# Two gated layers on one core: layer 1's projections in column halves, a new order of a pair's steps, and a last pair that is cut into parts

## The chip, the core and the metric

The kernel runs on one core of one Trainium2 chip. The metric is the device time of one execution in microseconds (us), taken as the median of several executions; the profile is one more execution with its own time. The engines are TensorE (PE: matrix products into PSUM; its weight loads are PEld), VectorE (DVE), ScalarE (ACT), GpSimd (POOL) and SyncE (SP, which issues the transfers). Each engine works through its own program in order and waits on semaphores that other engines raise. PSUM has eight banks of 512 fp32 columns on 128 partitions.

## The reference

Two layers, each with attention `s` and a gate `g`, on an input of 4 batches x 1024 tokens x 128 channels. The change is in the attention of layer 1: 8 heads of 64, causal, positions added to queries and keys.

```
xn = layernorm(x)
q, k, v = split(reshape(xn @ Wqkv.T, (B, T, 8, 192)))
q, k = q + pe, k + pe
scores = where(causal, (q @ k.T) / sqrt(64), -inf)
attn = softmax(scores) @ v
s = reshape(attn, (B, T, 512)) @ Wo.T
x = x + s * silu(g)
```

## The kernel before

Layer 0 and the mixture of experts of layer 1 come first. The expert loop runs over 64 steps (16 experts x 4 blocks of 512 tokens) and also does the first projections of the attention on its way: 8 value projections for batch 0 (`VALUES_AT`) and the 4 query and key projections of the first pair (`ASKED_AT`).

The attention then runs in a hand-written order over 16 pairs of heads (`PAIRS`; pair k has batch k // 4). A pair has two halves of 512 queries and 12 blocks (`STEPS`) of 128 keys: 4 in the first half, 8 in the second, with 512 to 128 columns by the causal border. While pair k is worked on, pair k+1 is prepared. The steps, with the engine and the line in the profile:

- `project` (PE, L1780): queries or keys of the next pair into bank 7, three f16 products of 512 columns with 128x128 weights. `add_positions` (DVE, L1321) takes them from there, `leading` (ACT, L847) and `lesser_rows` (POOL, L579) split them into two f16 parts. Bank 7 is single, so each `project` waits for the `add_positions` of the one before.
- `project_values1` (PE, L1769): one block of values into bank 6, three products of the same shape; `copy_values1` (ACT, L837) takes it.
- `scores1` (PE, L1807 and L1812): scores of the next pair in 12 pieces into banks 0 and 1, one piece at a time. `maxima1` (DVE, L1331) reduces each to row maxima; the next piece waits for that. After the last one, L1334 takes a minimum of two parts. `turn_maxima1` (PE, L1822) turns the maxima, `max_rows1` (ACT, L856) copies them.
- `turned_scores1` (PE, L1846, L1849, L1854): the transposed scores of block s into banks 2 and 3, with 64 rows of the array for each of the two heads. `exp1` (ACT, L969) writes the exponentials into a ring of 6 buffers; the next block waits for it.
- `products1` (PE, L1987): exponentials times values, fp32, 64 columns of the array for each head. `sum_step1` (POOL, L595, L597, L600) adds the exponentials up over the blocks of a half, `add_keys1` (PE, L1996) sums over keys with a matrix of ones into bank 6, `invert1` (DVE, L1366) takes the reciprocal, `output1` (DVE, L1374) multiplies.
- `project_output1` (PE, L2006) after every fourth pair, in two halves of 16 fp32 products with the whole array (two passes each); `add_gated1` (DVE, L1383 and L1386) multiplies by the gate and adds to x; SP stores a batch of 512 KB (L432) after both halves.

In this text T0 to T11 are a pair's `turned_scores1`, P0 to P11 its `products1`, S0 to S11 the `scores1` of the next pair, Z the two `add_keys1`. The profile writes the part of the array that a product uses ahead of its shape: 64*128 is half the rows, 128*64 half the columns, 128*128 the whole.

Of the kernel before, what the change touches and what calls it, by code (L numbers as in the profile page):

```python
# [11 lines left out]
P = 128  # L12
# [5 lines left out]
def gated_layers(nc, x_in, w_q, w_k, w_v, w_o, w_kgen, b_kgen, w_conv, b_conv,  # L18
# [30 lines left out]
    with ctx:  # L49
# [322 lines left out]
        def _(sp):  # L372
# [57 lines left out]
            for b in range(B):  # L430
                sp.wait_ge(x1_ready, (b + 1) * 2)
                sp.dma_start(out[b].rearrange("(t p) c -> p t c", p=P),  # L432
                             x_sb[:, b * T:(b + 1) * T, :]).then_inc(stored, 16)
            sp.wait_ge(stored, 16 * B)

        @block.gpsimd
        def _(pool):
# [165 lines left out]
            for k in range(PAIRS):  # L603
                sum_step1(k, 0)
                sum_step1(k, 1)
                sum_step1(k, 2)
                if k + 1 < PAIRS:
                    lesser_rows(k + 1, 0, 0)
                    lesser_rows(k + 1, 1, 0)
                    lesser_rows(k + 1, 0, 1)  # L610
                sum_step1(k, 3)
                sum_step1(k, 5)
                if k + 1 < PAIRS:
                    lesser_rows(k + 1, 1, 1)
# [4 lines left out]
                sum_step1(k, 10)  # L619
                sum_step1(k, 11)  # L620

        @block.scalar
        def _(act):
# [334 lines left out]
            def exp1(k, s):  # L958

                half, blk, c0 = place_of(s)  # L960
                i = k * STEPS + s
                if i == 0:
                    act.wait_ge(down_psum, T * E1)
                act.wait_ge(st_psum1, i + 1)
                if i >= RING:
                    act.wait_ge(pv1_psum, i - RING + 1)
                    old, s_old = (i - RING) // STEPS, (i - RING) % STEPS
                    act.wait_ge(sum1_step, sum_count(old, s_old + (1 if s_old in (0, HALF) else 0)))
                nc.scalar.activation(ring[s % RING][:, :, c0:BANK], ps[:, 2:4, c0:BANK], ACT.Exp, scale=SCALE).then_inc(e_ready1, 1)  # L969

            for k in range(PAIRS):
                exp1(k, 0)
                exp1(k, 1)
                if k + 1 < PAIRS:
                    leading(k + 1, 0, 0)
                    leading(k + 1, 1, 0)
                exp1(k, 2)
# [9 lines left out]
                exp1(k, 6)  # L987
                if k + 4 < PAIRS:
                    copy_values1(2 * k + 8)
                exp1(k, 7)  # L990
                exp1(k, 8)
                exp1(k, 9)
                if k + 1 < PAIRS:
                    max_rows1(k + 1, 0)
                exp1(k, 10)
                exp1(k, 11)
                if k + 1 < PAIRS:
                    max_rows1(k + 1, 1)
                if k + 4 < PAIRS:
                    copy_values1(2 * k + 9)  # L1000

        @block.vector
        def _(dve):
# [373 lines left out]
            def add_gated1(b, half):  # L1377

                n = 2 * b + half
                tiles = slice(n * HALF, (n + 1) * HALF)  # L1380
                dve.wait_ge(gate1_ready, 1)
                dve.wait_ge(y1_psum, n + 1)
                nc.vector.tensor_tensor(gate1[:, tiles, :], ps[:, 6, :].rearrange("p (t c) -> p t c", c=C),  # L1383
                                        gate1[:, tiles, :], ALU.mult).then_inc(prod1_ready, 1)
                dve.wait_ge(prod1_ready, n + 1)
                nc.vector.tensor_tensor(x_sb[:, tiles, :], x_sb[:, tiles, :], gate1[:, tiles, :], ALU.add).then_inc(x1_ready, 1)  # L1386

            for k in range(PAIRS + 1):
                if k + 1 < PAIRS:
                    add_positions(k + 1, 0, 0)  # L1390
                    add_positions(k + 1, 1, 0)
                if k:
                    invert1(k - 1, 1)
# [4 lines left out]
                if k:  # L1398
                    output1(k - 1, 1)
                if k + 1 < PAIRS:  # L1400
                    maxima1(k + 1, 2)
                    add_positions(k + 1, 1, 1)
                if k and k % 4 == 0:
                    add_gated1(k // 4 - 1, 1)
                if k + 1 < PAIRS:
                    maxima1(k + 1, 3)
                    maxima1(k + 1, 4)
# [11 lines left out]
                if k % 4 == 3:  # L1419
                    add_gated1(k // 4, 0)  # L1420
                if k + 1 < PAIRS:
                    maxima1(k + 1, 10)
                    maxima1(k + 1, 11)

        @block.tensor
        def _(pe):
# [330 lines left out]
            def project_values1(n, bank):  # L1757
# [9 lines left out]
                for i, (a, c) in enumerate(((0, 0), (1, 0), (0, 1))):  # L1767
                    wv = qkv_halves[:, c, :].rearrange("p (i f) -> p i f", i=4)[:, :, 2 * P:3 * P]
                    last = nc.tensor.matmul(ps[:, bank, :], x_halves[b][:, a, t * P:(t + 1) * P], wv, start=(i == 0), stop=(i == 2))  # L1769
# [3 lines left out]
            def project(k, w, half):  # L1773
# [53 lines left out]
            def turned_scores1(k, s):  # L1827
# [9 lines left out]
                if k or s:  # L1837
# [6 lines left out]
                for x, y in ((k1, q1), (k1, q2nd), (k2nd, q1)):  # L1844
                    for m in range(2):
                        nc.tensor.matmul(ps[:, 2 + m, c0:BANK], x[rows_of[m], keys], y[rows_of[m], queries], start=(x is k1 and y is q1),  # L1846
                                         stop=False)
                for m in range(2):
                    last = nc.tensor.matmul(ps[:, 2 + m, c0:BANK], even_share[rows_of[m], :], max_rows2[k % 2][rows_of[m], queries],  # L1849
                                            start=False, stop=not diagonal)  # L1850
                if diagonal:
                    for r in range(2):
                        for m in range(2):
                            last = nc.tensor.matmul(ps[:, 2 + m, c0 + r * D:c0 + (r + 1) * D], mask_block(mask_qk, swapped_qk, m, r),  # L1854
# [136 lines left out]
            def add_keys1(k, half):  # L1991

                pe.wait_ge(sum1_step, sum_count(k, STEPS - 1 if half else HALF - 1))
                bank6_free()
                for m in range(2):
                    last = nc.tensor.matmul(ps[m * D:(m + 1) * D, 6, :], ones_half, sums1[half][:, m, :], start=True, stop=True)  # L1996
# [3 lines left out]
            def project_output1(b, half):  # L2000

                pe.wait_ge(att1_ready, 2 * (4 * b + 3) + half + 1)
                bank6_free()
                for t in range(half * HALF, (half + 1) * HALF):
                    for f in range(4):
                        last = nc.tensor.matmul(ps[:, 6, t % HALF * C:(t % HALF + 1) * C], att1[(4 * b + f) % 6][:, t * P:(t + 1) * P],  # L2006
# [5 lines left out]
            for k in range(PAIRS + 1):  # L2012
# [4 lines left out]
                if k:  # L2017
                    add_keys1(k - 1, 1)
                if k + 1 < PAIRS:
                    project(k + 1, 1, 0)  # L2020
                if k < PAIRS:
                    turned_scores1(k, 1)
                if k:
                    products1(k - 1, 11)
                if k < PAIRS:
                    products1(k, 0)
                if k + 1 < PAIRS:
                    project(k + 1, 0, 1)
                if k < PAIRS:
                    turned_scores1(k, 2)  # L2030
                if k + 1 < PAIRS:
                    scores1(k + 1, 0)
                if k < PAIRS:
# [5 lines left out]
                if k + 1 < PAIRS:  # L2039
                    project(k + 1, 1, 1)  # L2040
                    scores1(k + 1, 2)
                if k and k % 4 == 0:
                    project_output1(k // 4 - 1, 1)
                if k < PAIRS:
                    turned_scores1(k, 4)
                    products1(k, 2)
                if k + 1 < PAIRS:
                    scores1(k + 1, 3)
                if k < PAIRS:
                    products1(k, 3)  # L2050
# [3 lines left out]
                if k < PAIRS:  # L2054
                    add_keys1(k, 0)
                    products1(k, 4)
                    products1(k, 5)
                    turned_scores1(k, 6)
                if k + 1 < PAIRS:
                    scores1(k + 1, 5)  # L2060
                    turn_maxima1(k + 1, 0)
                if k + 4 < PAIRS:
                    project_values1(2 * k + 8, 6)
                if k + 1 < PAIRS:
                    scores1(k + 1, 6)
                if k < PAIRS:
                    turned_scores1(k, 7)
                    products1(k, 6)
                if k + 1 < PAIRS:
                    scores1(k + 1, 7)  # L2070
# [4 lines left out]
                if k < PAIRS:  # L2075
                    products1(k, 7)
                    turned_scores1(k, 9)
                if k + 1 < PAIRS:
                    scores1(k + 1, 9)
                if k % 4 == 3:  # L2080
                    project_output1(k // 4, 0)
                if k < PAIRS:
                    products1(k, 8)
                if k + 1 < PAIRS:
                    scores1(k + 1, 10)
                if k < PAIRS:
                    turned_scores1(k, 10)
                    products1(k, 9)
                if k + 1 < PAIRS:
                    scores1(k + 1, 11)  # L2090
                if k < PAIRS:
                    turned_scores1(k, 11)
                    products1(k, 10)
                if k + 4 < PAIRS:
                    project_values1(2 * k + 9, 6)
                if k + 1 < PAIRS:
# [33 lines left out]
```

## Time and profile before

| what | us |
|---|---|
| median of 3 runs (lowest, highest) | 2498.78 (2492.98, 2500.79) |
| the profiled execution's own time | 2495.93 |
| its span, first to last instruction | 2494.2 |
| PE busy | 2373.2 (95%) |
| DVE busy | 2085.4 (84%) |
| ACT busy | 1635.7 (66%) |
| POOL busy | 1588.6 (64%) |

The span is what the rows show; what lies around it (1.73 us) is the same for every kernel of this kind. Start times are from the start of the span. A product's row on PE lasts longer than it holds the array, since products are pipelined: the next one starts before the row ends. What counts there is the distance between starts.

### The profile page before, as it was taken

The numbers are of one execution on the slowest core, as the hardware profiler recorded it, in microseconds if no ns is written. First come the engines' busy times: TensorE is split into PE (matmuls) and PEld (weight loads), VectorE is DVE, ScalarE is ACT, GpSimd is POOL, SyncE is SP. The second block draws the span as 40 slices with busy tenths as digits, with TensorE's granted clock in tenths as the row PEclk, the third lists the DMA queues.
The fourth block names the chain that finished last, engine by engine and source line by source line (L and its number), as shares of the span: only waits on it lengthen the run. The fifth ranks groups of instructions, "written<-read, shape, count | busy, mean of one in ns | idle before, by whom it ended". The sixth has DMA issues, their size and how long they took to land.

```text
span 2494.2 us, 47898 instructions
## 1 busy us (share of the span) xinstructions
PE 2373.2 (95%) x17448; PEld 1051.3 (42%) x17448; DVE 2085.4 (84%) x2418; ACT 1635.7 (66%) x3041; POOL 1588.6 (64%) x1321
## 2 busy tenths in 40 slices
PE   6889999999999999999999999799999999999997
PEld 3333333333333333333333333566677534343443
DVE  5499999899999999999999998788789866767674
ACT  5577677776667767677766676687888744444442
POOL 1178888778888778887778888421000176766665
PEclk9999999999999999999999999899999999999999
DMA  4000000000000000000000000200000000000000
GB/s 107 0 1 1 1 1 1 1 1 1 1 1 1 1 1 1 1 1 1 1 1 1 1 1 1 69 2 10 2 2 2 2 1 4 8 1 10 1 10 9
DMA packets 29357, 16.55 MB, mean 7 GB/s; under 512 B 8648, under 2 KB 28232, under 8 KB 29128
## 3 DMA queue, kind: packets, MB, share of 16 engines
q1 hardware_dynamic: 29128, 13.49, 2.1%
q8 instruction: 144, 2.36, 0.4%
q14 instruction: 85, 0.70, 0.1%
HBM read 11.39 MB, written 2.10 MB: 5 GB/s over the span
## 4 chain that ended last, share of the span: by engine, by line
PE 76%; DVE 15%; issue 4%; ACT 4%; DMA 0%; POOL 0%; SPq 0%; POOLq 0%; ACTq 0%; DVEq 0%
PE ps L1633 15%; PE ps L1594 8%; PE ps L1595 7%; PE ps L1571 5%; DVE negm L1099 5%; PE ps L1987 5%; PE ps L1846 4%; DVE big L1113 4%; PE ps L1610 2%; PE ps L1696 2%; PE ps L1807 2%; PE ps L1698 2%; PE ps L1697 2%; PE ps L1557 2%; PE ps L1780 2%
## 5 line engine op out<-in xcount | busy, mean ns | idle before, releaser
L489 POOL TENSOR_TENSOR att_t<-att_t,big 128x512 f32<-128x512 f32 x640 | 823.7, 1287 | 80.2 <-ACT big L741 7.8
L741 ACT ACTIVATE big<-ps 128x512 f32<-128x512 f32 x1024 | 575.9, 595 | 319.2 <-PE ps L1595 314.2
L1099 DVE TENSOR_REDUCE negm<-ps 128x16 f32<-128x1024 f32 x512 | 616.9, 1205 | 73.2 <-PE ps L1572 72.6
L1113 DVE TENSOR_TENSOR big<-big,ps 128x1024 f32<-128x1024 f32 x512 | 608.6, 1210 | 3.4 <-PE ps L1620 3.0
L1633 PE MATMUL ps<-big 128*64 128x512 f32 x2048 | 525.7, 614 | 0.0
L1594 PE MATMUL ps<-qhi,kst 128*128 128x512 f16 x1024 | 394.0, 385 | 9.9 <-ACT big L741 9.0
L1595 PE MATMUL ps<-q,kst 128*128 128x512 f16 x1024 | 389.7, 381 | 0.0
L489 POOL TENSOR_TENSOR att_t<-big 128x512 f32<-128x512 f32 x128 | 161.9, 1265 | 187.6 <-PE ps L1610 133.3
L1331 DVE TENSOR_REDUCE neg<-ps 128x2 bf16<-128x1024 f32 (+1 forms) x192 | 181.9, 947 | 78.8 <-PE ps L1812 39.1
L1571 PE MATMUL ps<-kst,qhi 64*128 64x512 f16 x512 | 198.7, 388 | 26.2 <-DVE negm L1099 25.4
L969 ACT ACTIVATE vbd<-ps 128x1024 f32<-128x1024 f32 (+3 forms) x128 | 107.2, 838 | 163.0 <-PE ps L1854 102.6
L1594 PEld LDWEIGHTS ps<-qhi,kst 128*128 128x128 f16 x1024 | 99.6, 97 | 249.7 <-issue 153.5
L1696 PE MATMUL ps<-vbd,big 128*128 128x128 f16 x1024 | 182.3, 222 | 21.8 <-DVE big L1286 21.7
L600 POOL TENSOR_TENSOR att_t<-att_t,vbd 128x1024 f32<-128x1024 f32 (+1 forms) x96 | 173.9, 1812 | 35.2 <-ACT vbd L969 30.2
L733 ACT ACTIVATE q<-ps 32x128 f16<-32x128 f32 x512 | 137.0, 268 | 90.3 <-PE ps L1582 85.8
L1633 PEld LDWEIGHTS ps<-big 128*64 128x64 f32 x2048 | 113.8, 136 | 189.2 <-issue 163.2
L471 POOL TENSOR_TENSOR q<-big,qhi 64x512 f16<-64x512 f32 x128 | 147.3, 1151 | 68.9 <-ACT qhi L723 68.9
L1698 PE MATMUL ps<-vbd,big 128*128 128x128 f16 x1024 | 182.2, 222 | 0.0
L1697 PE MATMUL ps<-big 128*128 128x128 f16 x1024 | 182.2, 222 | 0.0
L1305 DVE SCALAR_TENSOR_TENSOR big<-ps,att_t,big 128x128 f32<-128x128 f32 x508 | 142.6, 343 | 41.4 <-PE ps L1698 41.3
L822 ACT ACTIVATE big<-ps,b_sb 128x512 f32<-128x512 f32 x256 | 161.9, 683 | 15.6 <-DVE big L1286 14.1
L1286 DVE TENSOR_TENSOR big<-big 128x1024 f16<-128x1024 f32 x128 | 160.2, 1252 | 13.8 <-ACT big L829 13.0
(238 smaller groups left out, 4345.9 us busy)
## 6 DMA issues: line engine op xcount, KB each, us to landing
x_sb<-in_L_attn_hidden_states SPq DMA_DIRECT2D x4, 512.0 KB, 4.8
big<-in_L_ffn_W SPq DMA_DIRECT2D x8, 256.0 KB, 2.8
big<-in_L_ffn_w SPq DMA_DIRECT2D x4, 512.0 KB, 5.4
big<-in_L_ffn_w SPq DMA_DIRECT2D x8, 256.0 KB, 6.2
out_x<-x_sb SPq DMA_DIRECT2D x4, 512.0 KB, 3.2
big<-in_L_attn_Wqkv SPq DMA_DIRECT2D x1, 768.0 KB, 7.9
big<-in_L_attn_w_q SPq DMA_DIRECT2D x1, 512.0 KB, 5.5
big<-in_L_attn_w_o SPq DMA_DIRECT2D x1, 512.0 KB, 6.6
```

Source lines behind the costliest of these rows:

```text
L489: last = nc.gpsimd.tensor_tensor(w, e[:, 0] if u == 1 else w, e[:, u], ALU.add)
L741: nc.scalar.activation(weights_of(h)[:, u, :], ps[:, 2 + u % 2, :], ACT.Exp).then_inc(e_ready, 1)
L1099: nc.vector.tensor_reduce(negm[h % 2][:, t, 0:16], s_ps.rearrange("p (u c r) -> p c u r", u=U, c=NCH), mybir.AxisListType.XY, ALU.max, neg ...
L1113: nc.vector.tensor_tensor(e, e, ps[:, 5, :].unsqueeze(1).to_broadcast([P, 2, BANK]), ALU.mult).then_inc(p_ready, 1)
L1331: nc.vector.tensor_reduce(neg1[t // HALF + part][:, t % HALF, :], tiles, AX, ALU.max, negate=True).then_inc(s1_max, 1)
L1571: nc.tensor.matmul(ps[:, 0, :], qhi[i][near(g), tile], kst[near(g), g, 0:BANK], start=True, stop=True)
L1594: nc.tensor.matmul(dst, kst[:, g, u * P:(u + 1) * P], qhi[i][:, cols], start=True, stop=False)
L1595: nc.tensor.matmul(dst, kst2[:, g, u * P:(u + 1) * P], q2[i][:, cols], start=False, stop=True).then_inc(st_psum, 1)
L1633: last = nc.tensor.matmul(ps[m * D:(m + 1) * D, 4, :], V[:, g, u, :], weights_of(2 * k + m)[:, u, :], start=(u == 0), stop=(u == U - 1))
L1696: nc.tensor.matmul(dst, hi, w_hi, start=(f == 0), stop=False)
L1697: nc.tensor.matmul(dst, hi, w_lo, start=False, stop=False)
L1698: last = nc.tensor.matmul(dst, lo, w_hi, start=False, stop=(f == F1 // P - 1))
```

## The change

Column halves: `project` and `project_values1` issue six products instead of three, each with 64 of the 128 weight columns, the two of a couple into partitions 0 to 63 and 64 to 127 of the same bank. This also holds for the 12 projections in the expert loop.

Order: on PE, ACT, DVE and POOL the steps of a pair stand in another order. On PE, P11 of the pair before moves ahead of T1, S0 ahead of the third projection, S3 ahead of P2, P3 to P5 behind S5, the turned maxima and the two value projections go later, the first half of the output projection goes behind T10. On POOL the first two `lesser_rows` stand ahead of the pair's sums; on ACT the first two `leading` stand ahead of exp 1.

Last pair: its odd blocks use banks 0 and 1 (`bank_of`), so a block waits for the exp two before it. Blocks 10 and 11 aren't summed by POOL any more: `add_keys1` adds them straight from the ring, with four more products. The reciprocal and the product behind it run in two parts of 256 columns (`last_output`). Both halves of the last output projection come at the end, into banks 0 and 1. Each half of a batch is stored on its own (8 transfers of 256 KB).

```diff
+        def bank_of(k, s):
+            return 0 if k == PAIRS - 1 and s % 2 else 2
...
+            for n in range(2 * B):
+                b, half = n // 2, n % 2
+                sp.wait_ge(x1_ready, n + 1)
...
+            def last_output():
+                dve.wait_ge(z1_psum, 2 * PAIRS)
+                dve.wait_ge(att1_ready, 2 * PAIRS - 1)
+                for i in range(2):
+                    cols = slice(i * BANK // 2, (i + 1) * BANK // 2)
+                    nc.vector.reciprocal(zinv1[:, cols], ps[:, 6, cols]).then_inc(z1inv_ready, 1)
...
                 for i, (c, a) in enumerate(((0, 0), (0, 1), (1, 0))):
-                    last = nc.tensor.matmul(ps[:, 7, :], qkv_halves[:, c, c0:c0 + P],
-                                            x_halves[k // 4][:, a, half * BANK:(half + 1) * BANK], start=(i == 0), stop=(i == 2))
+                    for m in range(2):
+                        last = nc.tensor.matmul(ps[rows_of[m], 7, :], qkv_halves[:, c, c0 + m * D:c0 + (m + 1) * D],
+                                                x_halves[k // 4][:, a, half * BANK:(half + 1) * BANK], start=(i == 0), stop=(i == 2))
...
+                if k == PAIRS - 1 and s == 1:
+                    pe.wait_ge(s1_max, PAIRS * (SPLITS + 1))
+                elif k == PAIRS - 1 and s:
+                    pe.wait_ge(e_ready1, k * STEPS + s - 1)
+                elif k or s:
                     pe.wait_ge(e_ready1, k * STEPS + s)
...
+                tail = (STEPS - 2, STEPS - 1) if k == PAIRS - 1 and half else ()
+                pe.wait_ge(sum1_step, sum_count(k, STEPS - 1 - len(tail) if half else HALF - 1))
...
+                for s in tail:
+                    pe.wait_ge(e_ready1, k * STEPS + s + 1)
...
+                    if end and half and t >= HALF + 2:
+                        pe.wait_ge(att1_ready, 2 * PAIRS + 1)
```

PE at the start of a pair in the middle of the loop, before: the end of T0, two projections with Z between them, and the start of T1.

```order
L1854 MATMUL ps<-ident_h,wt 128x64 x2
L1854 MATMUL ps<-ident_h,mask_qk 128x64
L1780 MATMUL ps<-xnt,wt 128x512 x3
L1996 MATMUL ps<-att_t,wq_dup 64x512 x2
L1780 MATMUL ps<-xnt,wt 128x512 x3
L1846 MATMUL ps<-qhi,kst 128x384 x2
```

The same place after the change (L1805 is the projection, L2027 Z, L2017 a product, L1876 to L1884 a transposed score):

```order
L1884 MATMUL ps<-ident_h,wt 128x64 x2
L1884 MATMUL ps<-ident_h,mask_qk 128x64
L1805 MATMUL ps<-xnt,wt 64x512 x6
L2027 MATMUL ps<-att_t,wq_dup 64x512 x2
L1805 MATMUL ps<-xnt,wt 64x512 x6
L2017 MATMUL ps<-big 64x128 x2
L1876 MATMUL ps<-qhi,kst 128x384 x2
```

The projections now write 64 partitions at a time, as Z and the products do, and P11 of the pair before follows them directly.

PE in the middle of such a pair, before, from Z's products P4 and P5 on: T6, S5, the turned maxima, a value projection, S6, and the start of T7.

```order
L1987 MATMUL ps<-big 64x512 x4
L1846 MATMUL ps<-qhi,kst 128x512 x2
L1846 MATMUL ps<-q,kst 128x512 x2
L1846 MATMUL ps<-qhi,kst 128x512 x2
L1849 MATMUL ps<-wt 128x512 x2
L1807 MATMUL ps<-kst,qhi 128x128 x2
L1812 MATMUL ps<-ident_h,mask_kq 128x64
L1812 MATMUL ps<-ident_h,wt 128x64 x2
L1812 MATMUL ps<-ident_h,mask_kq 128x64
L1822 MATMUL ps<-ident_h,neg_0 64x128 x8
L1769 MATMUL ps<-wt,xnt 128x512 x3
L1807 MATMUL ps<-kst,qhi 128x512 x2
```

After, from S5 on: P3 to P5, T7, S6, P6, the turned maxima and S7 (L1832 and L1837 are the scores, L1847 the turned maxima).

```order
L1832 MATMUL ps<-kst,qhi 128x128 x2
L1837 MATMUL ps<-ident_h,mask_kq 128x64
L1837 MATMUL ps<-ident_h,wt 128x64 x2
L1837 MATMUL ps<-ident_h,mask_kq 128x64
L2017 MATMUL ps<-vbd,big 64x128 x2
L2017 MATMUL ps<-big 64x512 x4
L1876 MATMUL ps<-qhi,kst 128x512 x2
L1876 MATMUL ps<-q,kst 128x512 x2
L1876 MATMUL ps<-qhi,kst 128x512 x2
L1879 MATMUL ps<-wt 128x512 x2
L1832 MATMUL ps<-kst,qhi 128x512 x2
L2017 MATMUL ps<-vbd,big 64x512 x2
```

S6 no longer stands behind the turned maxima and the value projection; T7 and the three products stand ahead of it instead.

DVE at the end of the program, before: output, gate and sum of the first half, then reciprocal, output, gate and sum of the second.

```order
L1366 RECIPROCAL wk_dup<-ps 128x512
L1374 TENSOR_TENSOR big<-ps,wk_dup 128x512
L1383 TENSOR_TENSOR big<-ps,big 128x512
L1386 TENSOR_TENSOR x_sb<-x_sb,big 128x512
L1366 RECIPROCAL wk_dup<-ps 128x512
L1374 TENSOR_TENSOR big<-ps,wk_dup 128x512
L1383 TENSOR_TENSOR big<-ps,big 128x512
L1386 TENSOR_TENSOR x_sb<-x_sb,big 128x512
```

After:

```order
L1373 RECIPROCAL wk_dup<-ps 128x512
L1381 TENSOR_TENSOR big<-ps,wk_dup 128x512
L1401 RECIPROCAL wk_dup<-ps 128x256
L1404 TENSOR_TENSOR big<-ps,wk_dup 128x256
L1401 RECIPROCAL wk_dup<-ps 128x256
L1404 TENSOR_TENSOR big<-ps,wk_dup 128x256
L1390 TENSOR_TENSOR big<-ps,big 128x512
L1393 TENSOR_TENSOR x_sb<-x_sb,big 128x512
L1390 TENSOR_TENSOR big<-ps,big 128x512
L1393 TENSOR_TENSOR x_sb<-x_sb,big 128x512
```

The first half's gate and sum went behind the second half's reciprocal, which is in two parts.

## Rows read from the trace of the kernel before

**Rows 1.** Stretches: length, PE, PEld, DVE, ACT, POOL busy (count), PEclk, DMA.

```profile
1880.00:1940.00 60.00, 60.00 (x679) 42.17 (x677) 54.05 (x116) 48.34 (x66) 0.00 (x0) 1.00 0.01 2
...
2010.00:2450.00 440.00, 424.55 (x4020) 184.29 (x4016) 310.53 (x306) 191.45 (x275) 305.89 (x211) 1.00 0.02 5
...
1997.00:2003.00 6.00, 6.00 (x34) 1.77 (x32) 0.88 (x2) 1.43 (x2) 4.23 (x2) 0.55 0.00 0
...
2479.00:2494.00 15.00, 6.04 (x38) 5.53 (x34) 5.43 (x4) 0.00 (x0) 0.00 (x0) 0.77 0.12 35
```

**Rows 2.** Timeline of PE, start of pair 6: start, length, instruction, count.

```profile
2166.78 0.41 PE L1822 MATMUL ps<-ident_h,neg 128*64 128x128 bf16 x8
2167.12 0.39 PE L1846 MATMUL ps<-qhi,kst 64*128 64x512 f16 x2
...
2168.15 0.82 PE L1780 MATMUL ps<-xnt,wt 128*128 128x512 f16 x3
2168.90 1.08 PE L1996 MATMUL ps<-att_t,wq_dup 128*64 128x512 f32 x4
2169.92 0.82 PE L1780 MATMUL ps<-xnt,wt 128*128 128x512 f16 x3
```

**Rows 3.** Timeline of DVE over pair 6: the chain from positions to maxima.

```profile
2170.78 0.69 DVE L1321 TENSOR_TENSOR hcur_odd<-ps,vcur 128x512 f32<-128x512 f32 x1 [1.07 <-PE ps L1780]
2171.38 3.35 DVE L1366 RECIPROCAL wk_dup<-ps 128x512 f32<-128x512 f32 x1
2174.65 0.36 DVE L1331 TENSOR_REDUCE neg<-ps 128x2 bf16<-128x256 f32 x1
...
2181.67 3.35 DVE L1366 RECIPROCAL wk_dup<-ps 128x512 f32<-128x512 f32 x1
...
2186.29 1.23 DVE L1331 TENSOR_REDUCE neg<-ps 128x2 bf16<-128x1024 f32 x1 [0.99 <-PE ps L1807]
...
2196.41 0.17 DVE L1334 TENSOR_TENSOR neg<-neg,neg 128x8 bf16<-128x8 bf16 x1
```

**Rows 4.** Timeline of PE, same pair: S1, value projection, S6, turned maxima.

```profile
2175.15 0.29 PE L1807 MATMUL ps<-kst,qhi 64*128 64x256 f16 x2
...
2185.12 0.81 PE L1769 MATMUL ps<-wt,xnt 128*128 128x512 f16 x3 [0.47 <-issue]
2185.86 0.39 PE L1807 MATMUL ps<-kst,qhi 64*128 64x512 f16 x2
...
2196.66 0.41 PE L1822 MATMUL ps<-ident_h,neg 128*64 128x128 bf16 x8
```

**Rows 5.** Timeline of PE, pair 0: T7 after the gate on ACT.

```profile
1996.52 0.61 PE L1846 MATMUL ps<-qhi,kst 64*128 64x512 f16 x2 [2.17 <-ACT vbd L969]
```

**Rows 6.** Timeline of the last pair and the end.

```profile
2449.93 0.39 PE L1846 MATMUL ps<-qhi,kst 64*128 64x512 f16 x2
...
2464.64 9.32 POOL L600 TENSOR_TENSOR att_t<-att_t,vbd 128x1024 f32<-128x1024 f32 x4 [1.28 <-ACT vbd L969]
...
2465.70 1.02 ACT L969 ACTIVATE vbd<-ps 128x1024 f32<-128x1024 f32 x1 [1.13 <-PE ps L1849]
...
2469.81 3.84 PE L2006 MATMUL ps<-wt,big 128*128 128x128 f32 x32
...
2478.16 1.08 PE L1996 MATMUL ps<-att_t,wq_dup 128*64 128x512 f32 x4 [1.14 <-POOL att_t L600]
...
2479.29 3.36 DVE L1366 RECIPROCAL wk_dup<-ps 128x512 f32<-128x512 f32 x1 [4.12 <-PE ps L1996]
...
2483.43 5.58 PE L2006 MATMUL ps<-wt,big 128*128 128x128 f32 x32 [3.97 <-DVE big L1374]
2489.11 0.69 DVE L1383 TENSOR_TENSOR big<-ps,big 128x512 f32<-128x512 f32 x1 [5.74 <-PE ps L2006]
...
2490.56 0.37 SPq L432 DMA_DIRECT2D out_x<-x_sb  x1
```

**Rows 7.** DMA issues on the page: size, median time to landing.

```profile
out_x<-x_sb SPq DMA_DIRECT2D x4, 512.0 KB, 3.2
```

More of the change, by code:

```diff
@@ L429, in _ @@
             sp.dma_start(pos2[D:P, :], pos_t).then_inc(pos_loaded, 16)
[L430 to L434, printed above, removed]
+            for n in range(2 * B):
+                b, half = n // 2, n % 2
+                sp.wait_ge(x1_ready, n + 1)
+                sp.dma_start(out[b].rearrange("(t p) c -> p t c", p=P)[:, half * HALF:(half + 1) * HALF, :],
+                             x_sb[:, n * HALF:(n + 1) * HALF, :]).then_inc(stored, 16)
+            sp.wait_ge(stored, 16 * 2 * B)
         @block.gpsimd
@@ L603, in _ @@
             for k in range(PAIRS):
+                if k + 1 < PAIRS:
+                    lesser_rows(k + 1, 0, 0)
+                    lesser_rows(k + 1, 1, 0)
                 sum_step1(k, 0)
@@ L613, in _ @@
                 if k + 1 < PAIRS:
+                    lesser_rows(k + 1, 0, 1)
                     lesser_rows(k + 1, 1, 1)
@@ L1418, in _ @@
                     maxima1(k + 1, 9)
-                if k % 4 == 3:
+                    maxima1(k + 1, 10)
+                if k % 4 == 3 and k + 1 < PAIRS:
                     add_gated1(k // 4, 0)
                 if k + 1 < PAIRS:
-                    maxima1(k + 1, 10)
                     maxima1(k + 1, 11)
@@ L1768, in project_values1 @@
                     wv = qkv_halves[:, c, :].rearrange("p (i f) -> p i f", i=4)[:, :, 2 * P:3 * P]
-                    last = nc.tensor.matmul(ps[:, bank, :], x_halves[b][:, a, t * P:(t + 1) * P], wv, start=(i == 0), stop=(i == 2))
+                    for m in range(2):
+                        last = nc.tensor.matmul(ps[rows_of[m], bank, :], x_halves[b][:, a, t * P + m * D:t * P + (m + 1) * D], wv,
+                                                start=(i == 0), stop=(i == 2))
                 last.then_inc(v1_psum, 1)
@@ L1779, in project @@
                 for i, (c, a) in enumerate(((0, 0), (0, 1), (1, 0))):
[L1780 to L1781 removed]
+                    for m in range(2):
+                        last = nc.tensor.matmul(ps[rows_of[m], 7, :], qkv_halves[:, c, c0 + m * D:c0 + (m + 1) * D],
+                                                x_halves[k // 4][:, a, half * BANK:(half + 1) * BANK], start=(i == 0), stop=(i == 2))
                 last.then_inc(qk_psum, 1)
@@ L1845, in turned_scores1 @@
                     for m in range(2):
-                        nc.tensor.matmul(ps[:, 2 + m, c0:BANK], x[rows_of[m], keys], y[rows_of[m], queries], start=(x is k1 and y is q1),
+                        nc.tensor.matmul(ps[:, bank + m, c0:BANK], x[rows_of[m], keys], y[rows_of[m], queries], start=(x is k1 and y is q1),
                                          stop=False)
                 for m in range(2):
-                    last = nc.tensor.matmul(ps[:, 2 + m, c0:BANK], even_share[rows_of[m], :], max_rows2[k % 2][rows_of[m], queries],
+                    last = nc.tensor.matmul(ps[:, bank + m, c0:BANK], even_share[rows_of[m], :], max_rows2[k % 2][rows_of[m], queries],
                                             start=False, stop=not diagonal)
@@ L1991, in add_keys1 @@
             def add_keys1(k, half):
-                pe.wait_ge(sum1_step, sum_count(k, STEPS - 1 if half else HALF - 1))
+                tail = (STEPS - 2, STEPS - 1) if k == PAIRS - 1 and half else ()
+                pe.wait_ge(sum1_step, sum_count(k, STEPS - 1 - len(tail) if half else HALF - 1))
                 bank6_free()
                 for m in range(2):
-                    last = nc.tensor.matmul(ps[m * D:(m + 1) * D, 6, :], ones_half, sums1[half][:, m, :], start=True, stop=True)
+                    last = nc.tensor.matmul(ps[m * D:(m + 1) * D, 6, :], ones_half, sums1[half][:, m, :], start=True, stop=not tail)
+                for s in tail:
+                    pe.wait_ge(e_ready1, k * STEPS + s + 1)
+                    c0 = place_of(s)[2]
+                    for m in range(2):
+                        last = nc.tensor.matmul(ps[m * D:(m + 1) * D, 6, c0:BANK], ones_half, ring[s % RING][:, m, c0:BANK],
+                                                start=False, stop=(s == STEPS - 1))
                 last.then_inc(z1_psum, 1)
@@ L2000, in project_output1 @@
             def project_output1(b, half):
-                pe.wait_ge(att1_ready, 2 * (4 * b + 3) + half + 1)
-                bank6_free()
+                end = b == B - 1
+                if end:
+                    pe.wait_ge(e_ready1, PAIRS * STEPS)
+                else:
+                    bank6_free()
+                bank = half if end else 6
                 for t in range(half * HALF, (half + 1) * HALF):
+                    if end and half and t >= HALF + 2:
+                        pe.wait_ge(att1_ready, 2 * PAIRS + 1)
+                    else:
+                        pe.wait_ge(att1_ready, 2 * (4 * b + 3) + half + 1)
                     for f in range(4):
-                        last = nc.tensor.matmul(ps[:, 6, t % HALF * C:(t % HALF + 1) * C], att1[(4 * b + f) % 6][:, t * P:(t + 1) * P],
+                        last = nc.tensor.matmul(ps[:, bank, t % HALF * C:(t % HALF + 1) * C], att1[(4 * b + f) % 6][:, t * P:(t + 1) * P],
                                                 wt[:, col["o1"] + f * P:col["o1"] + (f + 1) * P],
@@ L2041, in _ @@
                     scores1(k + 1, 2)
+                if k < PAIRS:
+                    turned_scores1(k, 4)
+                if k + 1 < PAIRS:
+                    scores1(k + 1, 3)
                 if k and k % 4 == 0:
@@ L2087, in _ @@
                     turned_scores1(k, 10)
+                if k % 4 == 3 and k + 1 < PAIRS:
+                    project_output1(k // 4, 0)
+                if k < PAIRS:
                     products1(k, 9)
```

82 lines of the change are left out of this document (42 added, 40 removed).

## The prediction

> **What bounds the kernel now.** I read the stretches first, then the timelines of PE and DVE in one pair, then those of the last pair. All but the end of the span is PE's: in the expert loop it is busy 60.00 of 60 us, in the attention 424.55 of 440, DVE there only 310.53 [rows 1]. But a row of PE hides two sorts of loss that only the distance between starts shows. The first is a change of the part of the array that is in use. Three products of 512 columns at the granted 2.4 GHz take 0.64 us, yet Z starts 0.75 us after the projection ahead of it, and T0's end, Z's end and the next T cost the same [rows 2]: about 0.10 us for each change. I count 32 changes in a pair with values before and 26 after; in a pair without them 29 and 26. The second is a wait. S1 (2175.15) starts 0.14 us after the first maximum ends (2174.65 + 0.36), and that maximum stands behind a reciprocal of 3.35 us [rows 3, 4]. The value projection starts at 2185.12, right after the second reciprocal (2181.67 + 3.35) [rows 3, 4]. The turned maxima start at 2196.66, and DVE's last minimum ends at 2196.58 [rows 3, 4]. So in the loop a saving on PE alone is worth nothing where DVE's chain of scores and maxima ends last: that chain has to move too. A pair takes 2196.66 - 2166.78 = 29.88 us [rows 2, 4]. The end is a chain: POOL's sums, Z, reciprocal, output, projection, gate, store [rows 6].
>
> **Part 1, column halves.** Does a couple run at once? The nearest row is the turned maxima, also 64 columns of the array for each product: eight of 128 columns take 0.34 us to the next T0, of which 0.10 is the change [rows 2]. One after another they would hold the array 8 x 0.053 = 0.43. So couples run side by side, and I take 0.64 us for the six products as for the three. Bounds are 0 and +0.64 us a call.
>
> In the loop this removes changes beside Z and the products; in the expert loop it adds them. There 12 projections stand between products of the whole array, so each now costs two changes: 12 x 2 x 0.10 = +2.4 us, with nothing to hide it, since PE has no gap there [rows 1].
>
> A rule speaks against this part. The rows show that loads hide under the couple ahead: the eight turned maxima with eight loads fit into 0.34 us [rows 2]. The Trainium skill, "TensorE: Matmul & The Clock Gate", section "Part 3: Packing small matmuls — row/col tiling", says that a weight load overlaps products in flight only where the row group differs, and column halves share all rows. By that rule two couples a call would wait for their loads; the trace speaks against it, and the case is the third rival below.
>
> **Part 2, the order of a pair.** I follow pair 6 from its T0 (2167.12, taken as 0), with the durations of its own rows. Up to S1: the second projection ends at 3.36 instead of 3.45, since a change on either side of Z is gone but the first positions (0.69) now hold it up until 2.63. Then positions at 3.56 (before 3.66, row 2170.78), reciprocal to 7.51, maximum to 7.79, S1 at 7.93 instead of 8.03 [rows 3, 4]. All changes saved on PE up to there shrink to 0.1 us.
>
> S3 now stands ahead of P2 and waits 0.4 us for its maximum; in return P3 (0.27) and a change leave the way to Z. Z starts at 12.84 instead of 13.30, so the second reciprocal starts at 14.27 instead of 14.55 (2181.67) and the maximum behind it ends at 17.90. PE meanwhile does T6, S5, P3 to P5 and T7 and is free at 17.98. S6 starts at 18.04; before, it was 18.74 (2185.86), because the turned maxima, the value projection and that one's wait of some 0.5 us stood ahead of it [rows 4]. From S6 on, scores and maxima take turns: a maximum of two whole banks is 1.23 us [rows 3], 0.2 ahead of it and 0.14 behind it. That gives S7 at 19.8, S8 at 21.0, S9 at 23.0 (the value projection lies ahead of it), S10 at 25.0, S11 at 26.8, the turned maxima at 28.8 and the next T0 at 29.16: 0.72 less. If the first 0.1 is not kept, it is about 0.6. I take **0.65 for a plain pair** (k = 1, 2, 5, 6, 9, 10).
>
> In pairs 3, 7, 11 the half of the output projection now ends one step nearer to the last maximum, and the gate's two operations of 0.69 us hold that maximum up by 0.2: 0.4 saved. In pairs 4 and 8 the other half covers S3's wait: 0.9. Pair 12 saves 0.7, pairs 13 and 14, which have no value projection and so less to move, 0.45 each. Together 6 x 0.65 + 3 x 0.4 + 2 x 0.9 + 0.7 + 0.9 = **-8.5 us**, range -3 to -13.
>
> Queues that the order moves past: on POOL the first sum waits for two `lesser_rows` until 6.2, but the sum that Z needs ends at 10.6 and POOL's last at 0.9 in the next pair, where Z needs it at 1.7. On ACT, exp 1 waits behind the second `leading` until 4.9 and ends at 5.75; T2 wants it at 6.4. Both are covered, by 0.6 us or more.
>
> Pair 0 is different. There the gate holds ACT up, and T7 waits 2.17 us for exp 6 [rows 5]; PE then runs at 0.55 of its clock, mostly the lower level of 1.2 GHz, for 6 us [rows 1]. T7's time is set by ACT. Before, the value projection, the turned maxima and S6 were done by then; now they are not, and 0.65 + 0.25 + 0.2 us of them come after. I take **+1.3 us**, from 0 to +2.5.
>
> **Part 3, last pair and end.** Before, it takes 2490.56 - 2449.93 = 40.6 us from T0 to the store's issue [rows 6]. In it, PE waits for each exp (1.02) before the next block [rows 6]; with two sets of banks it doesn't. PE then comes to P10 at 20.5 us, and POOL's chain is last: four sums of 9.32 us [rows 6], now behind exp 5 and its own first sum (ends 12.0), end at 21.3. The two sums behind them (2.1 us before Z) are gone. Z with its four more products (256 and 128 columns, fp32) ends at 23.0, instead of 29.3. Then both halves of the projection run back to back, 3.77 each, to 30.8. DVE works under the first: two reciprocals of 1.7 (half of 3.35) and two products of 0.36 end at 27.3, and the columns that need the second are wanted only at 28.9. If a half reciprocal took the whole 3.35, the end would come 1.8 us later. The second half at the full clock is also 1.8 us shorter than before: PE no longer sits idle 3.97 us ahead of it (5.58 for what took 3.84 with the clock at 1.00; the stretch shows 0.77) [rows 1, 6]. Gate and sum 1.5, issue at 32.5: with 0.1 for POOL at the pair's start **-8.0 us**. The store is half as large; between 3.2 us [rows 7] and half of it I take 2.4: **-0.8**.
>
> **Sum.** +2.4 - 8.5 + 1.3 - 8.0 - 0.8 = -13.6. From the execution's own 2495.93 us that is 2482.3. The median of the runs lies 2.85 higher; from there it would be 2485.2. I take 2483.
>
> **Rivals.** *DVE's chain gives nothing back.* If S6's lead is lost in S7 to S11 (each 1.23 us reduction follows its score at once), the loop stays at 29.88 and what is left is 2.4 + 1.3 - 8.8 = -5.1: 2491. For it: the maxima end 0.08 us before they are used, and S1 does not move. Against it: 0.5 to 1 us of DVE idle time ahead of the maxima behind S6 [rows 3].
>
> *Halves one after another* (the slower end). If the second product of a couple starts only when the first is through, each of the 64 + 32 calls costs 0.64 us more: +61, 2544. It decides from 0.14 us a call (13.6 / 96). Against it: the turned maxima [rows 2]; they move 128 columns, not 512.
>
> *Loads in the open.* If each of the two later couples of a call waits for its loads (0.1 us, twice 96 calls), +20: 2503. This is the page's rule from part 1. Against it: the same eight products.
>
> *PE alone sets the pace.* If the six changes of a pair (0.6) are saved whole, and so are its waits (0.1 to 0.5 us each at S1, S4, S10, S11 and the value projection, some 1.3 in all), it is 2 us in 15 pairs: -30 for the -7.2 of loop and pair 0, so 2460. Against it: [rows 3, 4].
>
> **How the numbers follow.** Chances: forecast 0.76, no gain in the loop 0.13, halves in turn 0.03, loads 0.03, PE's pace 0.05. The forecast's own bounds are 2474 to 2491 (loop -3 to -13, pair 0, reciprocal, store, and some 3 us between executions). Taking in the first rival, the range is 2473 to 2493. Something over 0.3%, or 7.5 us, is what a measurement here can tell from no change. Faster by more than that: 0.82, nearly all of the forecast, PE's pace, and a little of the first rival; slower: 0.05; in between 0.13.
>
> **What would show it.** Couples of L1805 that start within 0.01 us of each other, and 0.64 us from first to last end. Plain pairs of 29.2 us, with S6 18.0 after T0. In the expert loop 0.2 us more for each projection. Z's end 23 us after the last T0, the last projection half in some 3.8 us, and the store issued 32.5 us after T0. It is wrong if a plain pair stays at 29.8, if pair 0 grows by over 3 us, or if the last pair waits for something other than POOL.

## The result, and the profile after

| | before | after |
|---|---|---|
| median of 7 runs each, us (lowest, highest) | 2495.73 (2492.98, 2500.79) | 2488.27 (2487.10, 2490.38) |
| the profiled execution's own time, us | 2495.93 | 2489.03 |

The ratio is 0.997, with a 95% interval of 0.9959 to 0.998. The kernel is 7.5 us faster, at the edge of the 0.3% that I called a measurable difference. That lies inside the range of 2473 to 2493, but the gain is about half of the 13.6 us that the sum forecast. (With seven runs the median before lies 0.2 us below the profiled execution, and not 2.85 above it, as the prediction had it from three.) The next table shows which half came. Its stretches are distances between the starts of PE rows: V0 is the first value projection in the expert loop, T0 the first transposed score of a pair. "End" runs from the last T0 to the end of the span.

| stretch | before | after | change | forecast |
|---|---|---|---|---|
| start to V0 | 1734.44 | 1735.60 | +1.16 | 0 |
| V0 to the first T0 | 241.17 | 243.81 | +2.64 | +2.4 |
| pair 0 | 34.50 | 35.98 | +1.48 | +1.3 |
| plain pairs (k = 1, 2, 5, 6, 9, 10), each | 29.88 | 29.69 | -0.19 | -0.65 |
| pairs 3, 7, 11, each | 33.53 | 33.0 | -0.53 | -0.4 |
| pairs 4, 8, each | 33.85 | 33.47 | -0.38 | -0.9 |
| pair 12 | 33.40 | 33.46 | +0.06 | -0.7 |
| pairs 13, 14, each | 29.43 | 29.68 | +0.25 | -0.45 |
| all 15 periods | 474.32 | 472.87 | -1.45 | -7.2 |
| end | 44.23 | 34.98 | -9.25 | -8.8 |

The +1.16 comes before any instruction that differs; in the experiments' kernels, which change nothing there either, V0 starts between 1732.81 and 1737.32, so it says nothing of the change. The rest of the sum holds within half a microsecond, except for one line: the pairs behind pair 0.

The stretches of after, as in [rows 1] (length, PE, PEld, DVE, ACT, POOL busy with counts, PEclk, DMA): expert loop and end.

```profile
1880.00:1940.00 60.00, 60.00 (x690) 42.62 (x689) 54.11 (x115) 48.31 (x68) 0.00 (x0) 1.00 0.01 2
...
2472.00:2487.00 15.00, 10.20 (x96) 8.61 (x92) 6.95 (x8) 0.39 (x1) 1.67 (x1) 1.00 0.12 36
```

PE is still full in the expert loop, and at the end the granted clock is 1.00 where [rows 1] had 0.77.

PE in pair 6 of after (T0 at 2170.91), which answers to [rows 2, 4]:

```profile
2170.91 0.39 PE L1876 MATMUL ps<-qhi,kst 64*128 64x512 f16 x2
...
2171.93 0.84 PE L1805 MATMUL ps<-xnt,wt 128*64 128x512 f16 x6
2172.61 1.02 PE L2027 MATMUL ps<-att_t,wq_dup 128*64 128x512 f32 x4
...
2188.93 0.38 PE L1832 MATMUL ps<-kst,qhi 64*128 64x512 f16 x2
...
2197.76 0.39 PE L1832 MATMUL ps<-kst,qhi 64*128 64x512 f16 x2
...
2200.25 0.41 PE L1847 MATMUL ps<-ident_h,neg 128*64 128x128 bf16 x8 [0.56 <-DVE neg L1341]
```

Two things are to be seen. Six half products take 0.68 us to the start of Z, less than the 0.75 of three whole ones and a change [rows 2]: couples run side by side (the first couple alone takes 0.41 us, little more than the 0.38 of one product), and their loads are hidden. And the walk through the pair holds for every score: S6 starts at 18.02 after T0 (forecast 18.04), S11 at 26.85 (26.8). Only the turned maxima come late, at 29.34 instead of 28.8, after 0.56 us of waiting for DVE's L1341.

DVE in the same pair, which answers to [rows 3]:

```profile
2175.05 3.35 DVE L1373 RECIPROCAL wk_dup<-ps 128x512 f32<-128x512 f32 x1
...
2185.12 3.35 DVE L1373 RECIPROCAL wk_dup<-ps 128x512 f32<-128x512 f32 x1
...
2198.25 1.22 DVE L1338 TENSOR_REDUCE neg<-ps 128x2 bf16<-128x1024 f32 x1 [0.63 <-PE ps L1837]
2199.51 0.69 DVE L1341 TENSOR_TENSOR neg<-neg,neg 128x8 bf16<-128x8 bf16 x1
```

The second reciprocal starts 14.21 after T0 (forecast 14.27), and the last maximum is through at 28.6. But the minimum of 8 columns behind it, L1341, takes 0.69 us; the same operation took 0.17 in [rows 3]. It ends at 2200.20. POOL at that time in after is at the sums of blocks 10 and 11, which take 1.26 and 0.73 us (one row for both):

```profile
2198.91 2.13 POOL L605 TENSOR_TENSOR att_t<-att_t,big 128x512 f32<-128x512 f32 x2
```

The first of the two ends at 2198.91 + 1.26 = 2200.17, and the minimum 0.03 us later. It is so in every pair but 3, 7 and 11 (in pair 0 it is the second of the two sums); near the end of pair 12, for one, the minimum starts at 2391.62 and takes 0.89, and the first sum runs from 2391.24 to 2392.50. In pairs 3, 7 and 11 the gate's operations hold the minimum back until the sum is over, and it takes 0.16; these pairs gained all of their forecast.

The end of after, which answers to [rows 6]:

```profile
2473.72 1.08 PE L2027 MATMUL ps<-att_t,wq_dup 128*64 128x512 f32 x4 [0.81 <-POOL att_t L605]
...
2475.50 1.76 DVE L1401 RECIPROCAL wk_dup<-ps 128x256 f32<-128x256 f32 x1 [9.72 <-PE ps L2032]
2475.60 7.41 PE L2051 MATMUL ps<-wt,big 128*128 128x128 f32 x64
2477.63 1.75 DVE L1401 RECIPROCAL wk_dup<-ps 128x256 f32<-128x256 f32 x1
...
2481.19 3.74 SPq L437 DMA_DIRECT2D out_x<-x_sb  x2
```

The last T0 is at 2452.28. Z waits for POOL and starts 21.44 later, the two reciprocals of 1.76 and 1.75 us lie beside the projection, and the projection's 64 products run without a gap in 7.41 us; [rows 6] had 3.84 + 5.58 and a wait of 3.97 ahead of the second half. The page's row for the store, to [rows 7]:

```profile
out_x<-x_sb SPq DMA_DIRECT2D x8, 256.0 KB, 2.3
```

### The profile page after: what moved, and what is told of

Read it like the earlier page. It is cut to its first block, busy times and chain, and to the rows that moved or that the text cites. A ratio compares the mean times of both kernels' runs of the same rounds, so it can differ in the third digit from the quotient of the medians.

```text
span 2487.3 us, 48491 instructions
## 1 busy us (share of the span) xinstructions
PE 2366.7 (95%) x17744; PEld 1056.3 (42%) x17744; DVE 2092.4 (84%) x2420; ACT 1638.9 (66%) x3041; POOL 1587.7 (64%) x1319
## 4 chain that ended last, share of the span: by engine, by line
PE 76%; DVE 16%; issue 4%; ACT 3%; POOL 1%; DMA 1%; SPq 0%; POOLq 0%; ACTq 0%; DVEq 0%
PE ps L1655 15%; PE ps L1616 8%; PE ps L1617 7%; PE ps L1593 5%; DVE negm L1106 5%; PE ps L2017 4%; DVE big L1120 4%; PE ps L1876 4%; PE ps L1632 2%; DVE neg L1338 2%; PE ps L1718 2%; PE ps L1832 2%; PE ps L1720 2%; PE ps L1719 2%; PE ps L1579 2%
## 5 line engine op out<-in xcount | busy, mean ns | idle before, releaser
L584 POOL TENSOR_TENSOR q<-hcur,qhi 128x512 f16<-128x512 f32 x32 | 38.6, 1205 | 301.1 <-ACT qhi L854 301.1
L1593 PE MATMUL ps<-kst,qhi 64*128 64x512 f16 x512 | 198.5, 388 | 26.8 <-DVE negm L1106 25.9
```

The lines of the kernel that those rows point to most:

```text
L1593: nc.tensor.matmul(ps[:, 0, :], qhi[i][near(g), tile], kst[near(g), g, 0:BANK], start=True, stop=True)
```

## The experiments

**The minimum with one tensor as its input.** My theory after the result: the loop's gain is in the new order, and L1341 gives it back, because POOL's sum holds up a DVE operation with two SBUF inputs. The Trainium skill, "SBUF — State Buffer", section "Who interferes with whom", says that a DVE instruction with two SBUF inputs contends with a GpSimd instruction that reads SBUF, and that a `tensor_reduce` on this chip never does. Rivals were that the two-part minimum is late for another reason, or that the order gives nothing. Here the two parts lie in one tensor, and a reduction takes their minimum.

```diff
-        neg1 = [sb(f"neg1_{i}", [P, HALF, 2], BF16) for i in range(3)]
+        neg1_parts = sb("neg1_parts", [P, 2, HALF, 2], BF16)
+        neg1 = [sb("neg1_0", [P, HALF, 2], BF16), neg1_parts[:, 0], neg1_parts[:, 1]]
+        low1 = sb("low1", [P, HALF, 2], BF16)
...
-                    nc.vector.tensor_tensor(neg1[1][:], neg1[1][:], neg1[2][:], ALU.min).then_inc(s1_max, 1)
+                    nc.vector.tensor_reduce(low1[:], neg1_parts[:].rearrange("p a t m -> p t m a"), AX, ALU.min).then_inc(s1_max, 1)
...
```

(and the turned maxima of the second half are taken from `low1`)

> The changed kernel, with the last minimum of a pair as a reduction over one tensor instead of an operation with two inputs in SBUF. Theory A (the minimum sits behind POOL's sum of block 10, which in the new order runs when the minimum is due): the minimum takes 0.25 us or less in every pair, plain pairs take 29.2 us instead of 29.69, pairs 13 and 14 some 28.95, pairs 4 and 8 some 33.0; first T0 to last T0 some 466.5 us instead of 472.9, and the time is 6.5 us lower, about 2482. Theory B (the minimum is slow for a reason of DVE's own, such as its distance from the reduction ahead of it): it stays at 0.55 to 0.9 us, pairs at 29.69, time unchanged.

Measured: 2482.71 us (2482.16 to 2483.31), ratio 0.9955 (0.9939 to 0.9972). The loop takes 466.27. Plain pairs take 29.18 (-0.70 against before), pairs 3, 7, 11 33.0 (-0.5), pairs 4 and 8 32.92 (-0.93), pair 12 32.74 (-0.66), pairs 13 and 14 29.00 (-0.43). DVE at the end of pair 6 of this kernel:

```profile
2196.20 1.23 DVE L1340 TENSOR_REDUCE neg_parts<-ps 128x2 bf16<-128x1024 f32 x1 [0.63 <-PE ps L1839]
2197.46 0.17 DVE L1343 TENSOR_REDUCE low<-neg_parts 128x8 bf16<-128x16 bf16 x1
```

and POOL beside it:

```profile
2196.87 2.13 POOL L607 TENSOR_TENSOR att_t<-att_t,big 128x512 f32<-128x512 f32 x2
```

POOL's sum runs where it ran in after, and the minimum takes 0.17 us under it, which agrees with that section of the Trainium skill on the reduction. The forecast's periods are there, each within 0.13 us. What held them back is the form of one instruction.

**The same from POOL's side.** The minimum stays as it is in after; the sums of the last two blocks are cut to 8 columns, so that this kernel leaves out most of blocks 10 and 11 in its sums over keys.

```diff
-                    last = nc.gpsimd.tensor_tensor(total[:, :, c0:BANK], total[:, :, c0:BANK], unit[:, :, c0:BANK], ALU.add)
+                    end = c0 + 8 if s >= STEPS - 2 else BANK
+                    last = nc.gpsimd.tensor_tensor(total[:, :, c0:end], total[:, :, c0:end], unit[:, :, c0:end], ALU.add)
```

> The changed kernel with POOL's last two sums of each half pair cut to 8 columns (the sums over keys then leave out most of blocks 10 and 11). The minimum itself is untouched. Theory A: with no sum of POOL under it, it takes about 0.17 us and plain pairs take 29.2 us. Theory B: 0.55 us or more, plain pairs 29.69.

Measured: 2482.59 us in a single run, plain pairs 29.17 to 29.26, the end 34.97. The groups of the minimum behind pair 0 (count, busy us, mean ns, idle before) read, for after,

```profile
L1341 DVE TENSOR_TENSOR neg<-neg,neg 128x8 bf16<-128x8 bf16 x14 | 8.6, 612 | 0.5
```

and for this kernel

```profile
L1342 DVE TENSOR_TENSOR neg<-neg,neg 128x8 bf16<-128x8 bf16 x14 | 2.3, 165 | 0.5
```

The same two-input minimum is quick once the sum is out of its way. Together the two runs leave POOL's sum as the cause. That it acts on the two inputs is not shown by them alone, as the reduction also differs in its operation and writes into a tensor of its own. Two lines in the trace of before speak for the inputs. L1157, a `tensor_tensor` of 128x128 with two SBUF inputs and an output of its own, took 0.29 us three times beside an idle POOL, and 1.51 us at 1578.64, under a POOL operation that had started at 1577.87 and ran until 1580.01. L1374, a `tensor_tensor` with one of its inputs in PSUM, took 0.68 to 0.69 us everywhere; at 2190.85, for one, it ran inside a POOL sum of 2.36 us.

**Is the reduction alone worth something?** The kernel before, with the edit of the first experiment only.

> The kernel before with the same reduction. There the minimum took 0.16 us and started when the sum was nearly through. Theory A: plain pairs stay at 29.88 within 0.1 us, first T0 to last T0 at 474.3 within 1.5 us. If the reduction is faster for a reason that has nothing to do with POOL's sum, pairs get shorter here too, by 0.3 us or more.

Measured: 2492.52 us in a single run. Plain pairs stay at 29.88, pairs 4 and 8 at 33.84, pairs 13 and 14 at 29.44. In before the minimum came at the very end of the sum (ahead of pair 6 it started at 2166.53, and the sum ran until 2166.60), and took 0.18 us in the mean:

```profile
L1334 DVE TENSOR_TENSOR neg<-neg,neg 128x8 bf16<-128x8 bf16 x14 | 2.5, 175 | 0.5
```

So the cost is the new order's own: it moved the minimum forward into a sum that stands where it stood. But before shows the hold-up too, on a small scale. In pairs 3, 7 and 11 its minimum took 0.22 to 0.23 us instead of 0.16, and each time it ended with a sum, here at the end of pair 3:

```profile
2102.26 0.72 POOL L600 TENSOR_TENSOR att_t<-att_t,big 128x256 f32<-128x256 f32 x1 [0.23 <-ACT big L969]
...
2102.77 0.22 DVE L1334 TENSOR_TENSOR neg<-neg,neg 128x8 bf16<-128x8 bf16 x1
```

The loop was shorter by 2.7 us, more than the 1.5 that I had allowed, all of it in pair 0 (31.83 instead of 34.50); that is another matter, below.

**Column halves alone, in the kernel before.**

```diff
-                    last = nc.tensor.matmul(ps[:, 7, :], qkv_halves[:, c, c0:c0 + P],
-                                            x_halves[k // 4][:, a, half * BANK:(half + 1) * BANK], start=(i == 0), stop=(i == 2))
+                    for m in range(2):
+                        last = nc.tensor.matmul(ps[rows_of[m], 7, :], qkv_halves[:, c, c0 + m * D:c0 + (m + 1) * D],
+                                                x_halves[k // 4][:, a, half * BANK:(half + 1) * BANK], start=(i == 0), stop=(i == 2))
```

(and the same in `project_values1`)

> The kernel before with the projections in column halves and nothing else. By the prediction: couples run side by side (0.64 us for six products), the stretch from the first value projection to the first T0 grows by 2.4 to 2.7 us for 12 times two changes of the array's part, and in the loop DVE's chain takes nearly all of the six changes saved: 0.1 to 0.2 us a plain pair, 1 to 3 us in the loop. Time unchanged within 2 us. Rival (PE sets the pace): 0.6 us a pair, 8 us in the loop. Rival (halves one after another): 3 us more a pair.

Measured: 2499.2 us in a single run, 3.3 above the profiled execution of before, where I had expected no more than 2. V0 to the first T0 is 243.80 (+2.63), a plain pair 29.77 to 29.79 (-0.1), the loop 473.47. By themselves the halves save 0.1 us in a pair, just what the prediction left of them up to S1, and lose 2.6 in the expert loop: with this order they cost more than they bring.

**Whole-array projections in the new order** (the first experiment's kernel, with `project` and `project_values1` as before).

```diff
-                    for m in range(2):
-                        last = nc.tensor.matmul(ps[rows_of[m], 7, :], qkv_halves[:, c, c0 + m * D:c0 + (m + 1) * D],
-                                                x_halves[k // 4][:, a, half * BANK:(half + 1) * BANK], start=(i == 0), stop=(i == 2))
+                    last = nc.tensor.matmul(ps[:, 7, :], qkv_halves[:, c, c0:c0 + P],
+                                            x_halves[k // 4][:, a, half * BANK:(half + 1) * BANK], start=(i == 0), stop=(i == 2))
```

> The kernel of e1 with every projection on the whole array again: the new order, the last pair's parts and the reduction, without column halves. If halves matter as the walk through a pair says: the stretch from the first value projection to the first T0 falls back from 243.8 to 241.2 us; a plain pair grows from 29.18 to 29.4, because a change of the array's part comes back into DVE's chain ahead of S1 and at the value projection ahead of S9; loop 3 us longer than e1's 466.3; time as e1 within 2 us. If the halves carry the gain of the new order, plain pairs go back to 29.7 or more.

Measured: 2485.89 us in a single run; V0 to T0 241.18, plain pairs 29.46, the loop 469.70. The time is 3.2 us above the first experiment's, not within 2 as expected, but 0.8 of that lies outside the span: 2.59 us here and 1.78 there, so what lies around the span is not always 1.73 us. Of the 0.70 us of a plain pair, 29.46 - 29.18 = 0.28 is the halves' and 0.42 the order's. Over the loop the halves bring 469.70 - 466.27 = 3.4, and in the expert loop they cost 2.6.

**Halves in the pair loop only** (the first experiment's kernel; the 12 projections in the expert loop are whole again).

```diff
+                    if bank == 7:
+                        last = nc.tensor.matmul(ps[:, bank, :], x_halves[b][:, a, t * P:(t + 1) * P], wv, start=(i == 0), stop=(i == 2))
+                        continue
...
+                    if k == 0:
+                        last = nc.tensor.matmul(ps[:, 7, :], qkv_halves[:, c, c0:c0 + P],
+                                                x_halves[k // 4][:, a, half * BANK:(half + 1) * BANK], start=(i == 0), stop=(i == 2))
+                        continue
```

> The kernel of e1 with column halves in the pairs' loop alone; the 12 projections in the expert loop use the whole array again. Expected: 241.2 us from the first value projection to the first T0 (2.6 less than e1), pairs as e1 (29.18), time 2480. If the 2.6 us came from elsewhere, it stays at 243.8.

Measured: 2479.42 us (2477.98 to 2482.34), ratio 0.9934 (0.9916 to 0.9952). V0 to T0 is back at 241.18, plain pairs stay at 29.18. The two changes of a projection between whole-array products are all that the expert loop lost.

**Pair 0 with the old neighbours of T7** (the kernel just shown; in pair 0 the turned maxima, the value projection and S6 stand ahead of T7 again).

```diff
+                if k == 0:
+                    turn_maxima1(k + 1, 0)
+                    project_values1(2 * k + 8, 6)
+                    scores1(k + 1, 6)
+                if k < PAIRS:
                     turned_scores1(k, 7)
...
```

(and the three steps no longer stand behind T7 in this pair)

> e6, and in pair 0 the turned maxima, the value projection and S6 ahead of T7, so that they run under the wait for the gate. Expected: pair 0 falls from 35.5 to about 34 us where PE's clock still falls to 1.2 GHz behind the wait, or to about 31 where it stays at 2.4 GHz; all other pairs as e6; time 2477 to 2479. If pair 0's length comes from the clock alone and not from the work left for behind the wait, it stays at 35.

Measured: 2477.35 us (2475.13 to 2480.95), ratio 0.9921 (0.9904 to 0.9938). This version is faster than both kernels of the change; whether it is faster than the one ahead of it stays open, as their intervals overlap. T7's wait shrank from 3.96 to 2.35 us, but in the profiled execution, the slowest of the four, pair 0 took 34.97 instead of 34.17, while the clock was lower for longer (below). By the expectation, 35 us is the outcome where the clock alone sets the length; one execution of each kernel does not show that.

**The last pair with one set of banks** (after, with `bank_of` giving 2 always and the wait on the exp just ahead).

```diff
-            return 0 if k == PAIRS - 1 and s % 2 else 2
+            return 2
```

> The changed kernel with all blocks of the last pair in banks 2 and 3 again, so that each block waits for the exp just before it. If that wait feeds POOL's chain (exp 5 is later by 1.5 us, and so are the five sums behind it): from the last T0 to the end of the span 36.5 us instead of 34.98. If POOL's chain sets the end by itself: 35.0 to 35.3.

Measured: 2490.71 us in a single run; the end is 36.46 instead of 34.98. POOL's first sum of the second half, where PE's wait for the exps comes out:

```profile
2463.39 2.37 POOL L602 TENSOR_TENSOR att_t<-big 128x1024 f32<-128x1024 f32 x1 [2.68 <-ACT big L976]
```

It starts 10.9 us after the last T0, and Z at 22.92 instead of 21.44. So the second set of banks is worth 1.5 us, and by way of POOL's chain, as the prediction had it.

## Why the prediction was right in part

**Couples.** Right: side by side, loads hidden, 0.68 us a call. The rivals of halves in turn and of loads in the open fall with that row and with the two kernels that hold the halves alone or leave them out. The rule quoted in part 1 (the Trainium skill, "TensorE: Matmul & The Clock Gate", "Part 3: Packing small matmuls — row/col tiling") would have added 0.2 us a call; here the rows leave 0.68 - 0.64 = 0.04 us for it at most.

**Expert loop.** Right: +2.4 forecast, +2.64 measured, and it vanishes when those 12 projections are whole.

**Order of a pair.** The walk up to the last maximum was right within 0.12 us at each row. The step that failed is the one behind it: "the turned maxima at 28.8 and the next T0 at 29.16", which took the minimum at the 0.17 us of [rows 3]. In its new place it starts in the middle of POOL's sum of block 10 and waits for that sum's end, so it takes 0.56 to 0.89 us. That leaves 0.19 of the 0.65 us in a plain pair, and turns pairs 13 and 14 into a loss. The loop's term of -8.5 was thereby -1.45 - 1.48 = -2.9; with the reduction in place of the minimum and pair 0's +1.03 in that run, it is 466.27 - 474.32 - 1.03 = -9.1. By the prediction's own signs, the plain pair of 29.69 lies nearer to the 29.8 that would have made it wrong than to the 29.2 forecast. At -2.9 the term also lies just outside its own bounds of -3 to -13, so that the total still came out inside the range is owed to the range's width, and not to the mechanism of the loop.

The numbers for it stood in the prediction. It had POOL's last sum end 0.9 us into the next pair, at 29.16 + 0.9 = 30.06. The two sums take 2.13 us, so the first would run from 27.9 to 29.2, with the minimum due at 28.6 in it. I moved POOL's queue and asked only who waits for POOL through a semaphore; I did not ask what runs on DVE meanwhile, and which operands it reads. The duration of 0.17 us was true of its old place alone, where the sum had some 0.1 us left; the 0.22 us of pairs 3, 7 and 11 could have told me so.

**Pair 0.** +1.3 forecast, +1.48 measured: T7 is set by ACT, and what stood in the gap now follows it. But this pair moves by more than that from one execution to the next, so the agreement says less than it seems to.

**Last pair and end.** Right: -8.8 forecast, -9.25 measured. Z's products were through at about 23.0 as forecast, and the store was issued at 32.3 instead of 32.5. The halved reciprocal took 1.76 and 1.75 us (I took 1.7), the store 2.3 (2.4).

**The other rivals.** That DVE's chain gives nothing back (2491, plain pairs of 29.88) came near in time and yet not in its mechanism: the scores kept their lead to S11, and the loss is in one instruction that the prediction had as fixed. PE alone does not set the pace: without the stall a plain pair is 29.18, with DVE's chain last.

## What to carry to other kernels

A duration read from a trace belongs to a place in the order: before an instruction is moved, look at what the other engines do beside it at its new time, not only at the semaphores. A small DVE operation on two SBUF operands that took 0.56 to 0.89 us instead of 0.16, and ended each time within 0.03 us of the end of a POOL operation, was held up by it here; one tensor and a reduction, or another moment, set it free. And a gain that lies at several places should be asked for place by place: the halves paid in the pair loop and cost nearly as much in the expert loop, where leaving them out was worth 2.6 us.

## What the runs showed of the hardware that I had not expected

A DVE minimum over 8 columns went from 0.16 to as much as 0.89 us under a POOL sum over 128x512 that it has no data in common with, while a reduction in its place took 0.17 us.

Pair 0's clock did not follow its wait. In before, PE waits 2.17 us for T7 [rows 5]; its clock then was, over the six us of this window (columns as in [rows 1]):

```profile
1996.00:2002.00 6.00, 5.48 (x26) 1.57 (x28) 0.69 (x1) 1.96 (x3) 4.69 (x2) 0.50 0.00 0
```

The kernel before with the reduction has the same order there and the same wait, 2.16 us, ended at 1994.89:

```profile
1994.00:2000.00 6.00, 5.11 (x44) 1.89 (x46) 2.17 (x3) 3.36 (x4) 4.80 (x3) 1.00 0.00 0
```

One fell to the lower level, 1.2 GHz, the other stayed at 2.4, and pair 0 took 34.50 and 31.83 us. After the longer wait of 3.96 us in the kernel with halves in the loop only, the clock was 0.57 for four us, and in the kernel with pair 0's old neighbours, after 2.35 us, it was 0.50 for six. What decides it is not settled by these runs; for the reading of other results it means that 2.7 us of a difference between two single executions can be this alone.
